# A decoder layer: the next batch's in-projection and convolutions placed in the attention's last group, one chain for two norms, and the gate's dots in the experts' stage

**Profiler page.** The page is one execution under the profiler, slowest core; times in us unless marked ns, Lnnn a source line. Parts: engine busy times, 40 slices in busy tenths (PEclk is TensorE's granted clock), DMA queues, the critical chain, the costliest instruction groups (busy, mean ns, idle before and its releaser), DMA issues. The chain is left out here.

```text
span 1804.6 us, 19456 instructions
## 1 busy us (share of the span) xinstructions
PE 1459.6 (81%) x6520; PEld 720.5 (40%) x6520; DVE 1285.0 (71%) x2029; ACT 818.7 (45%) x1586; POOL 645.6 (36%) x630
## 2 busy tenths in 40 slices
PE   5697879995987799877887899945677998589995
PEld 2353522242544232243543222422242223378784
DVE  5998488748996778389985886599948881543324
ACT  3643336756443256664433467453323665222221
POOL 2565341303864322207653322056634021212130
PEclk9899979997999889998998899979997998689998
DMA  4950362003002532021004420030034302157744
GB/s 120 343 159 1 105 138 57 14 13 130 19 1 56 143 67 49 14 94 55 1 10 127 107 58 26 2 132 10 0 95 104 67 26 84 49 160 248 237 153 140
DMA packets 128068, 153.87 MB, mean 85 GB/s; under 512 B 19109, under 2 KB 107694, under 8 KB 125920
## 3 DMA queue, kind: packets, MB, share of 16 engines
q1 hardware_dynamic: 124224, 143.96, 27.5%
q0 software_dynamic: 3744, 8.66, 1.3%
HBM read 102.82 MB, written 50.99 MB: 85 GB/s over the span
## 5 line engine op out<-in xcount | busy, mean ns | idle before, releaser
L170 PE MATMUL PS<-arena 128*32 128x512 f32 (+10 forms) x4150 | 832.0, 450 | 85.0 <-DVE maxs L1849 21.5
L170 PEld LDWEIGHTS PS<-arena 128*32 128x32 f32 (+3 forms) x4150 | 363.9, 128 | 525.4 <-ACT arena L1821 205.6
L1821 ACT ACTIVATE arena<-PS 128x512 f32<-128x512 f32 (+3 forms) x768 | 361.6, 547 | 226.5 <-PE PS L170 225.5
L1404 POOL TENSOR_TENSOR arena<-arena 128x1024 f32<-128x1024 f32 x124 | 292.7, 2362 | 215.6 <-DVE arena L1429 117.1
L1849 DVE TENSOR_REDUCE maxs<-PS 128x1 f32<-128x1024 f32 x256 | 298.0, 1215 | 42.1 <-PE PS L170 41.9
L1429 DVE TENSOR_TENSOR_SCAN arena<-PS,arena 128x1024 f32<-128x1024 f32 x128 | 292.1, 2282 | 0.1
L170 PE MATMUL PS<-arena,ident 128*128 128x512 f32 (+1 forms) x560 | 256.5, 584 | 5.4 <-DVE arena L1438 5.4
L1376 ACT ACTIVATE PS<-arena,A_neg 128x511 f32<-128x511 f32 x256 | 165.9, 681 | 202.8 <-DVE arena L1429 202.6
L1438 DVE TENSOR_TENSOR arena<-arena,PS 128x1024 f32<-128x1024 f32 x128 | 156.3, 1221 | 6.8 <-PE PS L170 2.7
L1565 POOL TENSOR_SCALAR_AFFINE_SELECT arena<-arena 128x128 f32<-128x128 f32 x256 | 73.0, 296 | 235.9 <-ACT arena L1821 232.3
L170 PE MATMUL PS<-bc,bc_sel 96*128 96x512 bf16 x128 | 51.8, 405 | 118.8 <-DVE arena L1438 112.4
(11 more groups left out here) (264 smaller groups left out, 1549.7 us busy)
## 6 DMA issues: line engine op xcount, KB each, us to landing
arena<-in_ew SPq DMA_DIRECT2D x46, 512.0 KB
arena<-stack_parts SPq DMA_DIRECT2D x288, 64.0 KB, 2.3
rows_in<-nil SPq DMA_DIRECT2D x16, 1088.0 KB, 12.6
arena<-b_rows SPq DMA_DIRECT2D x16, 1024.0 KB, 7.7
stack_parts<-arena SPq DMA_DIRECT2D x40, 384.0 KB, 2.6
arena<-stack_parts SPq DMA_DIRECT2D x96, 128.0 KB, 4.3
arena<-rows_in SPq DMA_DIRECT2D x23, 272.0 KB, 5.3
xn<-dens SPq DMA_DIRECT2D x24, 256.0 KB
```

What stands on the lines that cost most here:

```text
L170: return nc.tensor.matmul(o, l, r, start=start, stop=stop)
L1404: nc.gpsimd.tensor_tensor(b_sb[i % 2], u[:, 2 * kh:2 * kh + 2, :], Brow[:, n, :].unsqueeze(1).to_broadcast([P, 2, T]), ALU.mult).then_inc( ...
L1821: nc.scalar.activation(probs[(HG * s + h) % NPR][:, 0:N], ring_bank(n)[:, 0:N], ACT.Exp, scale=HD ** -0.5).then_inc(S["ring_read"], 1)
```

**Old kernel.**

- median of 3 runs: 1807.3 us (1805.04 to 1811.45)
- profiled execution: its time, its span: 1806.43 us, 1804.6 us
- TensorE (PE) busy: 1459.6 us, 81%
- VectorE (DVE) busy: 1285.0 us, 71%
- ScalarE (ACT) busy: 818.7 us, 45%
- GpSimd (POOL) busy: 645.6 us, 36%
- mean granted clock of TensorE: 0.925

**Computes.**

```python
# scan: xz = in_proj(layernorm(x)), convolution, selective scan
xz = einsum('bld,ed->bel', hidden_states, in_proj_w)
x, z = split(xz, 2, axis=1)
xc = conv_general_dilated(pad(x, D_CONV - 1), conv_w, ..., feature_group_count=D_INNER)
x = silu(xc + conv_b[None, :, None])
x_dbl = einsum('bdl,kd->bkl', x, x_proj_w)          # dt_in, Bm, Cm
delta = softplus(einsum('brl,dr->bdl', dt_in, dt_proj_w) + dt_proj_b)
h = dA_t * h + dBu_t                                # 512 steps
y = (y + x * D) * silu(z); out_proj
# attention: causal (512 keys) + context (1024 keys), 16 heads of 16
# experts, on the layer norm of the attention's output
abel_out = gelu(xn @ abel_w + abel_b)
topw, topi = top_k(xn @ moe_gate_w + moe_gate_b, 2)
moe_out = sum over the two experts, then three rotations expm(gens[i])
gate = sigmoid(concatenate([abel_out, moe_out]) @ gc_w + gc_b)
return residual + abel_out * (1 - gate) + moe_out * gate
```

**Modification.** Between batches, `attend(b)` now normalises the next batch's input, turns it and makes its x half of the in-projection between the steps of the last group, from step 5 on; VectorE copies the four parts and convolves them into `xs`. The z half of the in-projection stays in `entry`, one part before the last group's sums are spread and three after the output projection. The two norms are written as one: the second root is taken of w = v * EPS + var beside the first, in one chain on twice as many columns, and the scale of the second norm is v * y1 * y2. The gate's dots with `abel` leave `place` and run in the experts' stage, and ScalarE copies `selT`, behind Gelu and ahead of the load of the Exp table. `split` stands ahead of the residual.

```diff
-        froot = sb("froot", [P, 2, 3, TT])
+        froot = sb("froot", [P, 3, 2, TT])
+        fscale = sb("fscale", [P, TT])
...
+        def convolve(dve, link, src, dst, m):
+            dve.wait_ge(S["xp_ready"], m + 1)
+            link(nc.vector.tensor_scalar(dst[:, m, :], src[:, m, 0:T], conv_w[:, m, 0:1], conv_b[:, m:m + 1],
+                                         ALU.mult, ALU.add))
+            for j in range(1, DCONV):
+                ins = nc.vector.scalar_tensor_tensor(dst[:, m, :], src[:, m, j:j + T], conv_w[:, m, j:j + 1],
+                                                     dst[:, m, :], ALU.mult, ALU.add)
+                if j < DCONV - 1:
+                    link(ins)
+            ins.then_inc(S["xc_ready"], 1)
...
@@ experts_vector
-                    if b == 0:
-                        link(nc.vector.tensor_scalar(ab_all[:, :, DM], abel_gate[:], gcb[:, 0:1], -1.0, ALU.add, ALU.mult))
+                    told = abel_gate[:, TT * b:TT * (b + 1)]
+                    for t in range(TT):
+                        link(nc.vector.tensor_tensor_reduce(out=turn_out, in0=part[:, t, 0:DM], in1=gcw[:, 0:DM],
...
+                    link(nc.vector.tensor_scalar(part[:, :, DM], told, gcb[:, 0:1], -1.0, ALU.add, ALU.mult))
...
@@ entry, gpsimd: before x1 += xnF
-                        pool.wait_ge(S["bc3_ready"], 2)
+                        pool.wait_ge(S["fxT_mm"], 2)
...
@@ entry, tensor
-                    to_columns(pe, xnE, TT * ends, 0)
-                    if ends:
-                        spread_sums()
-                    pe.wait_ge(S["xT_ready"], 2 + 2 * ends)
-                    for m in range(2 * DT):
-                        if ends and m == DT:
-                            project()
...
+                elif begins:
+                    gates_in(range(1))
+                    spread_sums()
+                    steps_in()
+                    project()
+                    gates_in(range(1, DT))
...
@@ entry, scalar
+                elif begins:
+                    for m in range(DT):
+                        inputs_in(m)
+                    gates_out(0)
+                    rows_out()
+                    for m in range(1, DT):
+                        gates_out(m)
                     nc.scalar.activation(table_at[:], dt_b[:, 0:1], ACT.Exp)
...
                     nc.scalar.activation(ab[:, :, 0:DM], ab[:, :, 0:DM], ACT.Gelu).then_inc(S["abel_ready"], 1)
+                    act.wait_ge(S["wT_mm"], 1)
+                    nc.scalar.activation(selT[:], bank(6)[0:NE], ACT.Copy).then_inc(S["wT_ready"], 1)
                 if begins:
                     link(nc.scalar.activation(table_at[:], dt_b[:, 0:1], ACT.Exp))
...
@@ entry, vector
+                    v, w = fvar[:, 0, :], fvar[:, 1, :]
+                    fed(nc.vector.tensor_scalar(v, fmv[:, :, 1], EPS, None, ALU.add))
+                    fed(nc.vector.scalar_tensor_tensor(w, v, EPS, fmv[:, :, 1], ALU.mult, ALU.add))
+                    inverse_root(fed, fvar[:], froot[:])
...
+                    fed(nc.vector.tensor_tensor(fscale[:], v, froot[:, 1, 0, :], ALU.mult))
+                    fed(nc.vector.tensor_tensor(fscale[:], fscale[:], froot[:, 1, 1, :], ALU.mult))
...
@@ place
-                    dve.wait_ge(S["wT_mm"], 1)
-                    nc.vector.tensor_copy(selT[:], bank(6)[0:NE]).then_inc(S["wT_ready"], 1)
-                    dve.wait_ge(S["abel_ready"], 1)
-                    for t in range(TT):
-                        fed(nc.vector.tensor_tensor_reduce(out=dots, in0=ab[:, t, 0:DM], in1=gcw[:, 0:DM],
...
@@ entry, vector: order
                 if ends:
                     last_sums()
-                if begins:
-                    dve.wait_ge(S["xT_mm"], 2 + 2 * ends)
-                    nc.vector.tensor_copy(xT[:, 1, :], bank(1)).then_inc(S["xT_ready"], 1)
-                    link(nc.vector.memset(xp[:, :, 0:3], 0.0))
-                if ends:
                     last_heads()
-                if begins:
-                    conv(0)
-                    conv(1)
-                    conv(2)
-                if ends:
-                    residual()
-                    norm_first()
-                if begins:
-                    conv(3)
-                if ends:
-                    norm_second()
                 if begins:
                     split()
                 if ends:
+                    residual()
+                    norms()
                     columns()
...
@@ attend, tensor
+                def next_input(i):
+                    if i == 0:
+                        to_columns(pe, xnE, TT, 2)
+                    elif i <= DT:
+                        pe.wait_ge(S["xT_ready"], 4)
+                        for k in range(KM):
+                            last = mm(bank(i - 1), in_w[:, k, (i - 1) * P:i * P], xT[:, k, :], k == 0, k == KM - 1)
+                        last.then_inc(S["inproj_mm"], 1)
...
+                        if g == NG - 1 and b + 1 < NB and k >= NEXT_AT:
+                            next_input(k - NEXT_AT)
...
@@ attend, vector: behind the last maxima
+                if b + 1 < NB:
+                    dve.wait_ge(x_loaded, 16 * (b + 2))
+                    normalise(dve, link, x_sb, xnE)
+                    link(nc.vector.memset(xp_next[:, :, 0:3], 0.0))
+                    dve.wait_ge(S["xT_mm"], 4)
+                    for k in range(KM):
+                        nc.vector.tensor_copy(xT[:, k, :], bank(2 + k)).then_inc(S["xT_ready"], 1)
+                    for m in range(DT):
+                        dve.wait_ge(S["inproj_mm"], m + 1)
+                        nc.vector.tensor_copy(xp_next[:, m, 3:3 + T], bank(m)).then_inc(S["xp_ready"], 1)
+                        convolve(dve, link, xp_next, xs, m)
```

More of the change, by code:

```diff
@@ L325, in decoder @@
         YT_AT = 3 * NPAR * HG * T // 2
+        XP_AT = NAR - 8 * T - 2 * HG * TC // 2
         ar_start(scan_at + NS * T)
@@ L336, in decoder @@
         powers_end = used[0]
+        xp_next = arena[:, XP_AT:XP_AT + DT * (T + 4)].rearrange("p (k n) -> p k n", k=DT)
         xnE = arena[:, 2 * T:2 * T + TT * DM].rearrange("p (t n) -> p t n", t=TT)
@@ L367, in decoder @@
         xTF = ar(KM * T).rearrange("p (k n) -> p k n", k=KM)
-        ar_start(NAR - TOPK * TT * RW - DM)
-        dots = ar(DM)
         ar_start(NAR - TOPK * TT * RW)
@@ L702, in experts_vector @@
                     link(nc.vector.tensor_tensor(rest, rest, part[:, :, 0:DM], ALU.add))
-                    if b == 0:
-                        link(nc.vector.tensor_scalar(ab_all[:, :, DM], abel_gate[:], gcb[:, 0:1], -1.0, ALU.add, ALU.mult))
+                    told = abel_gate[:, TT * b:TT * (b + 1)]
+                    for t in range(TT):
+                        link(nc.vector.tensor_tensor_reduce(out=turn_out, in0=part[:, t, 0:DM], in1=gcw[:, 0:DM],
+                                                            scale=1.0, scalar=0.0, op0=ALU.mult, op1=ALU.add,
+                                                            accum_out=told[:, t:t + 1]))
+                    link(nc.vector.tensor_scalar(part[:, :, DM], told, gcb[:, 0:1], -1.0, ALU.add, ALU.mult))
                     nc.vector.tensor_tensor(part, part, bias_all[:, TT * b:TT * (b + 1), :], ALU.subtract)\
@@ L921, in tensor, with gates_in, steps_in @@
                     pe.wait_ge(load_w, 16 * len(FIRST))
-                if begins:
-                    to_columns(pe, xnE, TT * ends, 0)
-                    if ends:
-                        spread_sums()
-                    pe.wait_ge(S["xT_ready"], 2 + 2 * ends)
-                    for m in range(2 * DT):
-                        if ends and m == DT:
-                            project()
-                        if m >= 5:
-                            pe.wait_ge(S["xp_ready"], m - 4)
+                def gates_in(ms):
+                    for m in ms:
+                        pe.wait_ge(S["xp_ready"], min(m + 1, DT) if b == 0 else DT)
                         for k in range(KM):
-                            last = mm(bank((2 + m) % 5), in_w[:, k, m * P:(m + 1) * P], xT[:, k, :],
+                            last = mm(bank((6 + m) % 5), in_w[:, k, (DT + m) * P:(DT + m + 1) * P], xT[:, k, :],
                                       k == 0, k == KM - 1)
                         last.then_inc(S["inproj_mm"], 1)
-                if begins:
+                def steps_in():
                     pe.wait_ge(S["xp_ready"], DT)
@@ L941, in tensor @@
                     last.then_inc(S["xdbl_mm"], 1)
+                if b == 0:
+                    to_columns(pe, xnE, 0, 0)
+                    pe.wait_ge(S["xT_ready"], 2)
+                    for m in range(DT):
+                        for k in range(KM):
+                            last = mm(bank((2 + m) % 5), in_w[:, k, m * P:(m + 1) * P], xT[:, k, :],
+                                      k == 0, k == KM - 1)
+                        last.then_inc(S["inproj_mm"], 1)
+                    gates_in(range(DT))
```

(96 more changed lines are left out.)

**Forecast.** TensorE was taken to bound both sides of the seam, so moved work is paid where it lands. 1807.3 - 6 (three transitions) - 2.4 (last norms) gave about 1799 us, range 1789 to 1809.

**Effect.** Change in run time: -0.19%.

| | before | after |
|---|---|---|
| median | 1806.32 us (20 runs) | 1803.51 us (20 runs) |
| profiled execution: its time, its span | 1806.43, 1804.6 us | 1805.08, 1803.4 us |
| TensorE busy | 1459.6 us, 81% | 1473.0 us, 82% |
| VectorE busy | 1285.0 us, 71% | 1289.5 us, 72% |
| ScalarE busy | 818.7 us, 45% | 812.7 us, 45% |

The ratio is 0.9981, with a 95% interval of 0.9974 to 0.9988: the kernel is 2 to 5 us faster, under 0.3% over the whole interval. The profiled execution of after is one of the slower ones, 1.6 us over its median.

What follows compares the result with a forecast made beforehand.

Steps and rivals of the forecast that it cites:

- The last group grows by 8.1 us: Attention's last group: eight moved transposes (1.07 us) and four product pairs (7.03 us) are paid in full, 8.1 us.
- The transition loses the same 8.1 us and half a us of waits: After the last group: moved work and small waits leave, so the experts' columns start 8.6 us earlier.
- The tail gives 1.5 us: End of transition: selT's copy leaves VectorE (2.46 us), but ScalarE copies it before its 1.28 us table load; 1.5 left.
- One transition sums to -2.0 us: Per transition between batches: +8.1 - 8.6 - 1.5 = -2.0 us; three make -6.
- The last norms give 2.4 us with the hold kept: Last transition, second root's steps (5.15 us): the 2.33 us hold stays on the new scale; some 2.4 us go.
- The dots in the experts' stage are hidden: Experts' stage: the gate's dots moved there are hidden; the sum has no term for them.
- The strongest way to the other side: Inserted pairs break the scores-ScalarE ring; last group grows over 11 us each time, tail gives nothing: 1813 us; slower 0.13.

**Why the prediction had the direction right and the size wrong.**

The prediction was 1799 us, about 8 us less; 2.8 us were measured, ratio 0.9981 (0.9974 to 0.9988). The direction was right, the size a third.

The main cause of the small gain is that TensorE sets the pace on both sides of the seam between two batches, so that the move itself gains little, and that two costs which the sum held at nothing took 7 us of the rest: half-clock stretches behind the attention's last values, and the gate's dots in the experts' stage. With both removed the kernel took 1796.5 us (ratio 0.9938, 0.9924 to 0.9951) in place of 1803.5.

That TensorE sets the pace is shown from both sides. The in-projection's products and transposes, moved into the attention's last group, made steps 4 to the end of that group 8.16 us longer, and the stretch behind it up to the experts' columns 7.66 us shorter. With half of those products left out, the group was 3.44 us shorter for 3.43 us less of TensorE's work: all of it is paid. The convolutions left the transition, and the 13 us that VectorE saved there bought nothing that the rows show, since it did not set the end. With the gate's dots and the copy of `selT` put back where they were, so that only the seam and the norms differ from before, it took 79.2 us from step 4 to the scan, against 78.7 us in the kernel before.

Point by point:

- The last group grows by 8.1 us: measured 8.16.
- The transition loses the same 8.1 us and half a us of waits, 8.6 in all: this step failed, and 7.66 us was measured. It had no term for the clock. Behind the last values TensorE waits 0.8 us for ScalarE and does sixteen products of 4 columns; then the granted clock fell to half (0.50, the lower of the two levels in these traces) for 3.2 us and longer, and the first part of the in-projection's z half took 3.03 us and the spread of the sums 2.60. With four products of 128x128, results unused, put into that wait, both ran at full clock (1.96 and 1.95 us), the stretch fell from 28.07 to 26.45 us, and the whole kernel took 1799.1 us. The half clock costs 1.6 us in each of three transitions; without it the transition loses 9.3 us, more than predicted. The half clock came in 11 of 12 such transitions of four traces with the new order and without the added products, in none of six with them, and in none of six with the old order. The wait and the sixteen products alone do not explain it, as the old order has the same ones (0.81 and 1.92 us), with eight transposes and the spread behind them, at full clock; what else must come together is not shown. The Trainium skill, "TensorE: Matmul & The Clock Gate", section "What's actually happening", says that the default state is throttled and that activity releases the throttle. This case agrees so far as the four added products kept the clock at 1.00.
- The tail gives 1.5 us because ScalarE's table load limits it: measured 1.38, and the scan did wait 1.10 us for ScalarE.
- One transition sums to -2.0 us: measured -0.88. With the four added products it was -2.5, so the clock is the difference.
- The last norms give 2.4 us with the hold kept: measured 2.34, and a hold of 2.34 us stands on the new scale. The prediction gave no reason why the hold would stay. In all eight traces it falls on the VectorE step of 4 columns that starts just behind GpSimd's add of the residual, which takes 2.34 us, and the two end together; between batches, where the add comes later, the same step takes 0.16 us in each of them. So the held step is most likely the one that meets this add; no run moved the add to show it. With the norms alone put into the kernel before, the time fell by 7.5 us (ratio 0.9958, 0.9945 to 0.9972), more than the whole change gained (0.9974 to 0.9988). The chain's own 2.3 us are not all of it: in that run's trace the output projection ahead of the norms had the full clock that the trace before lacked (7.17 us in place of 10.20), and the attention started 2.6 us sooner with 9 us less at half clock. Its six runs had a mean granted clock of 0.926 to 0.931, against 0.919 to 0.926 in eleven of the kernel before. Why is not settled.
- The dots in the experts' stage are hidden: this step failed outright. At tile 14 VectorE waits over 10 us for the last residual's load, and the dots stood between this load and the copy of the next rows that TensorE needs. TensorE's wait went from 4.17 to 6.67 us and the spacing of two tiles from 13.4 to 16.4 us, 3.0 us lost. With the dots ahead of that wait, where VectorE is idle, the wait was 4.97 us, the spacing 14.0 us, and the kernel took 1799.8 us.

By the traces' rows: three transitions -2.7, the last norms -2.3, the dots +3.0, which leaves -2.0; the first entry and the stretch between the last columns and the experts' first tile give -0.5 and -0.8. The four stretches from a scan's start to step 4 of the last group behind it, whose steps the change leaves alone, took 2.1 us more in sum. That makes -1.2 us, the difference of the two profiled spans (1804.6 and 1803.4 us); the medians differ by 2.8 us, as the profiled execution of the changed kernel lies 1.6 us above its median.

The strongest way to the other side, that each inserted pair breaks the ring between scores and ScalarE, did not come: the group grew by TensorE's own work and no more.

**What to carry to other kernels.**

Work moved from one stretch to another on the engine that bounds both is worth little: of 8.2 us moved here, 1.1 us came back with the clock full and nothing with the half-clock stretch. Look at what is left on that engine in each stretch, and price the move at zero until a wait is shown that it fills. An engine that is mostly idle in a stage still has places there where its order matters: find its longest wait for a load, and put added work ahead of it, not behind it. When a move changes what stands around a wait, look at the granted clock there afterwards; here 1.2 us of filler products made the stretch 1.6 us shorter.

**What was not expected of the hardware.**

The granted clock fell to half (0.50) behind a wait of 0.8 us and sixteen products of 4 columns in 1.92 us, although TensorE was never without work there for as much as a us; with four more products in that wait it stayed at 1.00, and in the kernel before, with the same wait and the same sixteen products, it stayed at 1.00 too.

And steps that no kernel here changed vary by whole us with the clock. From the last scan step to the first Exp of the attention, behind batches 1 to 3, eight traces show 55.7 to 59.2 us: at most 55.9 us where 4.4 to 4.6 us of the stretch were at half clock, at least 58.5 us where 13.5 us or more were. The output projection behind batch 3 took 10.2 us in three traces, 8.6 in four and 7.2 in one. So a single profiled execution compares stretches well and whole spans badly, and a change can gain or lose in code that it does not touch.
